# A two-layer attention and FFN kernel: new instruction orders on all engines, and a different split of the norms between ScalarE and VectorE

## The diff under test

- The second norm (hz) of chunk 1 goes from VectorE to ScalarE, and that of chunk 3 from ScalarE to VectorE: ScalarE has chunks 0 and 1, VectorE chunks 2 and 3. VectorE's norm is now one step for each tile.
- The integers of fc1 are converted on VectorE, not on GpSimd.
- GpSimd norms 3 tiles of layer 1, not 7, and does 17 splits of half rows, not 18; ScalarE and VectorE do the others.
- The lists of all engines, the tables of banks, and the order of the small products are new. The matrix products are the same; the dummy ones that fill the start are 13 + 5 + 2 + 1 + 5 steps where they were 14 + 5 + 2 + 1 + 3.

The diff, cut to the first part of each list:

```diff
...
-        LOWS_BY_POOL = (1, 1, 0, 2, 1, 0, 1, 0, 1, 2, 1, 1, 2, 2, 1, 2)
-        NORMS_BY_POOL = (0, 1, 0, 1, 0, 0, 1, 0, 1, 0, 0, 0, 1, 0, 1, 1)
-        HZ_BY_ACT = (0, 3)
+        LOWS_BY_POOL = (2, 1, 2, 0, 1, 0, 0, 0, 2, 1, 0, 1, 2, 2, 2, 1)
+        NORMS_BY_POOL = (0, 0, 0, 1, 0, 0, 0, 0, 0, 1, 1, 0, 0, 0, 0, 0)
+        HZ_BY_ACT = (0, 1)
...
@@ gpsimd
             wv_low()
             roots(0, slice(0, 1))
             roots(0, slice(1, 2))
-            fc1_integers()
             roots(1, slice(0, 2))
+            fc2_integers()
+            h_lo(0)
+            fc2_scales()
+            roots(2, slice(0, 2))
+            h_lo(1)
             half_bias()
-            h_lo(0)
+            roots(3, slice(0, 2))
             residual_of_ffn(0)
-            fc2_integers()
-            h_lo(1)
-            roots(2, slice(0, 2))
-            fc2_scales()
-            roots(3, slice(0, 2))
             residual_of_ffn(1)
+            row_lo(0, 0)
             row_lo(0, 1)
+            row_lo(1, 0)
             residual_of_ffn(2)
-            row_lo(1, 1)
             residual_of_ffn(3)
+            row_lo(2, 0)
+            row_lo(2, 1)
             residual(0)
-            row_lo(3, 0)
-            row_lo(3, 1)
             residual(1)
...
@@ scalar
             second_norm(0)
             x_hi(0)
             h_columns(0)
+            values_hi(0)
             k_hi(0)
-            values_hi(0)
+            second_norm(1)
             x_hi(1)
             h_columns(1)
+            hidden_rows(0, 0)
             k_hi(1)
+            hidden_rows(0, 1)
             values_hi(1)
-            hidden_rows(0, 0)
-            hidden_rows(0, 1)
             hidden_rows(0, 2)
             hidden_rows(0, 3)
             hidden_rows(1, 0)
@@ -897,216 +892,219 @@
             hidden_rows(1, 3)
             exp_table()
             exp(0)
+            exp(1)
             row_hi(0, 0)
             row_hi(0, 1)
-            exp(1)
+            row_hi(1, 0)
+            row_hi(1, 1)
             half_tanh(0)
-            row_hi(1, 0)
             exp(2)
-            row_hi(1, 1)
             row_hi(2, 0)
+            exp(3)
             row_hi(2, 1)
-            second_norm(3)
-            exp(3)
+            half_tanh(1)
+            x_hi(2)
             row_hi(3, 0)
             row_hi(3, 1)
+            x_hi(3)
+            k_hi(2)
             exp(4)
-            x_hi(2)
-            x_hi(3)
-            h_columns(2)
             exp(5)
             row_hi(4, 0)
-            k_hi(2)
             row_hi(4, 1)
+            h_columns(2)
+            h_columns(3)
             row_hi(5, 0)
-            half_tanh(1)
             row_hi(5, 1)
             exp(6)
+            k_hi(3)
             silu_table()
+            values_hi(2)
...
@@ vector
-            def second_norm(c):
+            def second_norm(c, i):
+                t = CT * c + i
                 dve.wait_ge(roots_ready, c + 2)
-                for t in range(c * CT, (c + 1) * CT):
-                    ins = v.tensor_scalar(hz[:, t, :], x_sb[:, t, :], mv[:, t, 0:1],
-                                          rs[:, 1, t:t + 1], ALU.subtract, ALU.mult)
-                ins.then_inc(hz_dve_ready, 1)
+                v.tensor_scalar(hz[:, t, :], x_sb[:, t, :], mv[:, t, 0:1], rs[:, 1, t:t + 1],
+                                ALU.subtract, ALU.mult).then_inc(hz_dve_ready, 1)
...
             moments(0)
             variances(0)
+            row_statistics(4)
             attention_weights_lo()
-            row_statistics(4)
             row_statistics(5)
             first_norm(0)
             first_norm(1)
@@ -1351,260 +1348,268 @@
             second_bias(0)
             row_statistics(6)
             row_statistics(7)
+            fc1_integers()
             moments(1)
+            variances(1)
             row_statistics(8)
-            variances(1)
             row_statistics(9)
             row_statistics(10)
+            x_lo(0)
             row_statistics(11)
-            x_lo(0)
             row_statistics(12)
-            row_statistics(13)
-            row_statistics(14)
-            row_statistics(15)
+            h_hi(0)
             first_norm(4)
             first_norm(5)
             first_norm(6)
             first_norm(7)
-            h_hi(0)
-            second_norm(1)
+            second_bias(1)
+            values_lo(0)
+            k_lo(0)
+            row_statistics(13)
+            row_statistics(14)
+            moments(2)
+            row_statistics(15)
             x_lo(1)
-            k_lo(0)
-            values_lo(0)
-            moments(2)
-            k_lo(1)
             moments(3)
-            values_lo(1)
             h_hi(1)
             variances(2)
+            variances(3)
+            k_lo(1)
+            values_lo(1)
             row_max(0)
             row_max(1)
-            variances(3)
+            second_norm(2, 0)
+            second_norm(2, 1)
+            second_norm(2, 2)
+            second_norm(2, 3)
+            second_norm(3, 0)
+            second_norm(3, 1)
+            second_norm(3, 2)
+            second_norm(3, 3)
             first_norm(8)
             first_norm(9)
             first_norm(10)
             first_norm(11)
-            second_norm(2)
-            ffn_out(0)
-            inverse(0)
-            row_lo(0, 0)
-            row_max(2)
-            twice_silu(0)
-            inverse(1)
-            second_bias(3)
             first_norm(12)
-            row_lo(1, 0)
             first_norm(13)
             first_norm(14)
             first_norm(15)
-            inverse(2)
+            inverse(0)
+            row_max(2)
+            ffn_out(0)
             row_max(3)
             row_max(4)
-            row_lo(2, 0)
-            row_lo(2, 1)
+            twice_silu(0)
+            inverse(1)
...
@@ tensor
                 else:
-                    pe.wait_ge(hz_dve_ready, HZ_BY_DVE.index(c) + 1)
+                    pe.wait_ge(hz_dve_ready, CT * (HZ_BY_DVE.index(c) + 1))
...
             keep_busy(4)
             attention_weights()
-            keep_busy(14)
+            keep_busy(13)
             x_columns(0)
             keep_busy(5)
             h_columns(0)
             keep_busy(2)
+            values(0)
             k_columns(0)
-            values(0)
             keep_busy(1)
             x_columns(1)
-            keep_busy(3)
+            keep_busy(5)
             h_columns(1)
-            k_columns(1)
-            values(1, (A_lo_ready, 1))
-            fc1(0, 0, (xt_lo_ready, 1))
-            fc1(0, 1, (h32_ready, 1))
-            logit(0, (v_lo_ready, 1), (xt_lo_ready, 2))
-            fc1(0, 2, (k_lo_ready, 1))
-            fc1(0, 3, (h32_ready, 2))
-            logit(1, (v_lo_ready, 2), (y_ready, 1))
-            fc1(1, 0, (k_lo_ready, 2))
-            fc1(1, 1, (y_ready, 2))
-            fc1(1, 2, (y_ready, 3))
+            fc1(0, 0)
+            k_columns(1, (A_lo_ready, 1))
+            fc1(0, 1, (xt_lo_ready, 1))
+            values(1, (h32_ready, 1))
+            fc1(0, 2, (v_lo_ready, 1))
+            fc1(0, 3, (k_lo_ready, 1))
+            logit(0, (h32_ready, 2), (y_ready, 1))
+            logit(1, (k_lo_ready, 2), (y_ready, 2))
+            fc1(1, 0, (xt_lo_ready, 2))
+            fc1(1, 1, (y_ready, 3))
+            fc1(1, 2, (v_lo_ready, 2))
             fc1(1, 3, (y_ready, 4))
             fc2(0, (y_ready, 5))
             logit(2, (y_ready, 7))
-            fc2(1, (y_ready, 8))
             logit(3, (exp_done, 1))
             logit(4, (exp_done, 2))
+            fc2(1, (y_ready, 8))
             logit(5, (exp_done, 3))
-            weighted(0, (gate0_ready, 1))
-            x_columns(2, (exp_done, 4))
+            x_columns(2, (gate0_ready, 1))
+            weighted(0, (exp_done, 4))
             x_columns(3, (exp_done, 4))
-            weighted(1, (o_read, 1))
-            h_columns(2, (exp_done, 5))
-            k_columns(2, (exp_done, 5))
...
```

More of the change, by code:

```diff
@@ L624, in _ @@
             layer1_high()
+            residual(3)
+            residual(4)
             layer1_low()
-            residual(5)
+            root(0)
             layer1_negated(wneg_hi, w1_hi, 2)
             layer1_negated(wneg_lo, w1_lo, 3)
-            root(0)
+            norm(3)
+            residual(5)
+            row_lo(8, 0)
+            row_lo(8, 1)
             residual(6)
-            row_lo(8, 1)
-            norm(1)
-            norm(3)
             row_lo(9, 0)
-            row_lo(9, 1)
             residual(7)
-            row_lo(10, 1)
+            expert_high(0)
             root(1)
@@ L641, in _ @@
             residual(9)
-            norm(6)
-            expert_high(0)
             expert_low(0)
+            expert_high(1)
             row_lo(12, 0)
             row_lo(12, 1)
-            expert_high(1)
-            residual(10)
+            expert_low(1)
             row_lo(13, 0)
             row_lo(13, 1)
-            expert_low(1)
             expert_high(2)
+            residual(10)
```

(298 more changed lines are left out.)

497 lines of the change are left out of this document (202 added, 295 removed).

## The program it belongs to

```python
x = L0_attn_x                        # (2, 1024, 128)
xn = layernorm(x)
q, k, v = xn @ Wq.T, xn @ Wk.T, xn @ Wv.T
s = softmax(q @ k.T) / sqrt(128) @ v                # over the 1024 tokens of a sequence
h = layernorm(xn) * gamma + beta
w1, w2 = (q1 - 128) * scales1, (q2 - 128) * scales2 # (128, 512), (512, 128)
g = silu(xn + 0.5 * (silu(h @ w1 + b1) @ w2 + b2))
x = x + s * g

xn = layernorm(x)
q, k, v = in_proj(xn)                # 16 heads of 8
s = out_proj(softmax(q @ k.T / sqrt(8)) @ v)        # over the first axis: 2 positions
w = softmax of the two largest of xn @ router, 0 for the other six experts
gate, up = minimum(xn @ Wg[e] + bg[e], 7), clip(xn @ Wu[e] + bu[e], -7, 7)
g = silu(sum over e of w[e] * (((up + 1) * gate * sigmoid(1.702 * gate)) @ down[e] + bd[e]))
return x + s * g
```

## The kernel as it stood

| | |
|---|---|
| median of 3 runs | 194.43 us (194.42 to 194.89) |
| profiled execution's own time | 194.36 us |
| its span in the trace | 192.6 us |
| TensorE matmul busy | 177.7 us, 92% |
| VectorE busy | 158.4 us, 82% |
| ScalarE busy | 148.3 us, 77% |
| GpSimd busy | 131.9 us, 68% |
| granted TensorE clock, mean | 0.994 of full speed |

### Its profile

The page is one execution under the profiler, slowest core; times in us unless marked ns, Lnnn a source line. Parts: engine busy times, 40 slices in busy tenths (PEclk is TensorE's granted clock), DMA queues, the critical chain, the costliest instruction groups (busy, mean ns, idle before and its releaser), DMA issues.

```text
span 192.6 us, 3849 instructions
## 1 busy us (share of the span) xinstructions
PE 177.7 (92%) x1208; PEld 108.5 (56%) x1208; DVE 158.4 (82%) x351; ACT 148.3 (77%) x259; POOL 131.9 (68%) x163
## 2 busy tenths in 40 slices
PE   5995999989899999897869999998999999999981
PEld 4994478576686869583565444453544444354430
DVE  1879997979794796699698997999988995899844
ACT  3264799979999995988877979688969899659830
POOL 1847595556299978697888998627750664999730
PEclk9999999999999999999999999999999999999997
DMA  6890002976952299859864431341452151323601
GB/s 195 243 358 31 3 0 54 139 126 125 167 108 57 45 173 112 117 123 149 160 118 136 142 109 54 134 143 36 132 159 66 54 158 62 93 72 141 211 33 54
DMA packets 41126, 22.12 MB, mean 115 GB/s; under 512 B 34762, under 2 KB 35314, under 8 KB 40978
## 3 DMA queue, kind: packets, MB, share of 16 engines
q1 hardware_dynamic: 40674, 21.40, 48.5%
q10 hardware_dynamic: 432, 0.47, 0.7%
HBM read 12.36 MB, written 1.11 MB: 70 GB/s over the span
## 4 chain that ended last, share of the span: by engine, by line
PE 53%; DMA 14%; ACT 14%; DVE 7%; issue 6%; SPq 4%; POOL 1%; ACTq 0%; DVEq 0%
PE PAIR L1780 14%; DMA pT_hi<-qk_hi 8%; PE PAIR L1642 8%; PE PAIR L1644 7%; PE PAIR L1643 7%; ACT probs L792 4%; SPq L334 4%; DMA pT_lo<-qk_lo 4%; ACT qk_hi L801 3%; PE PAIR L1659 3%; DMA w_sb<-w 2%; PE PAIR L1832 2%; DVE hz L1156 2%; PE PAIR L1733 2%; PE PAIR L1648 1%
## 5 line engine op out<-in xcount | busy, mean ns | idle before, releaser
L1780 PE MATMUL PAIR<-hT,down_sb 128*128 128x512 f32 x62 | 31.1, 598 | 0.5 <-DVE s_sb L1309 0.5
L563 POOL TENSOR_TENSOR qk_lo<-probs,qk_hi 128x512 f16<-128x512 f32 x18 | 21.3, 1196 | 11.5 <-ACT qk_hi L801 6.3
L571 POOL TENSOR_TENSOR hT<-yT,gate 128x512 f32<-128x512 f32 x16 | 20.3, 1276 | 10.1 <-PE PAIR L1780 8.0
L819 ACT ACTIVATE PAIR<-gate 128x512 f32<-128x512 f32 x32 | 18.8, 596 | 10.4 <-DVE gate L1294 10.0
L1733 PE MATMUL PAIR<-v_hi,pT_hi 128*128 128x128 f16 x128 | 22.2, 219 | 4.4 <-DMA pT_lo<-qk_lo 4.3
L1642 PE MATMUL PAIR<-x1T_hi,gup_hi 128*128 128x512 f16 x64 | 24.3, 380 | 0.0
L1644 PE MATMUL PAIR<-x1T_hi,gup_lo 128*128 128x512 f16 x64 | 24.3, 379 | 0.0
L1643 PE MATMUL PAIR<-x1T_lo,gup_hi 128*128 128x512 f16 x64 | 24.3, 379 | 0.0
L1294 DVE TENSOR_SCALAR gate<-PAIR,vecs_sb 128x512 f32<-128x512 f32 x32 | 23.2, 744 | 1.1 <-PE PAIR L1644 0.8
L1301 DVE SCALAR_TENSOR_TENSOR yT<-PAIR,gate 128x512 f32<-128x512 f32 x32 | 21.7, 688 | 2.8 <-ACT PAIR L819 1.0
L829 ACT ACTIVATE x_sb<-PAIR,up_room 128x512 f32<-128x512 f32 x32 | 21.2, 679 | 2.9 <-PE PAIR L1644 2.7
(11 more groups left out here) (212 smaller groups left out, 466.2 us busy)
## 6 DMA issues: line engine op xcount, KB each, us to landing
gate<-halved_dram SPq DMA_DIRECT2D x16, 256.0 KB, 3.2
x_sb<-halved_dram SPq DMA_DIRECT2D x16, 256.0 KB, 3.4
x_sb<-x SPq DMA_DIRECT2D x4, 256.0 KB, 4.1
gup_sb<-gup SPq DMA_DIRECT2D x1, 1024.0 KB
out<-hz SPq DMA_DIRECT2D x3, 256.0 KB, 3.7
down_sb<-down SPq DMA_DIRECT2D x1, 512.0 KB
w_sb<-w1s SPq DMA_DIRECT2D x1, 260.0 KB
q_sb<-q ACTq DMA_DIRECT2D x1, 256.0 KB, 5.3
```

Source lines behind the costliest of these rows:

```text
L563: g.tensor_tensor(prow_lo[j][:, r], probs[:, j, r], prow_hi[j][:, r], ALU.subtract).then_inc(row_lo_pool, 1)
L1780: mm(SUM_BANK[c], down_sb[:, e, :], actw[:, n % 2, :], start=(e == 0), stop=(e == EXPERTS - 1)).then_inc(down_done, 1)
```

## Timing with the edit

Faster: a run takes 1.0% less time than it did.

| | before | after |
|---|---|---|
| median of 20 runs each | 194.81 us | 193.81 us |
| lowest and highest | 193.73, 195.19 | 191.24, 195.84 |
| profiled execution's own time | 194.36 us | 192.17 us |
| its span in the trace | 192.6 us | 190.4 us |

The ratio after to before is 0.9897 (95% interval 0.9870 to 0.9923): about 1% faster, or 2 us.

A forecast was written before the change was run, and what follows sets the result against it. TensorE has no gap from 140 to 170 us, so time can come only from earlier gaps and the tail: 194.4 - 0.8 - 1.0 + about 0.3 for what won't reach the end = 192.9 us, range 190.8 to 195.2.

The forecast's parts named there:

- faster as the likelier side: Whole kernel: chance of faster 0.60, within 0.3% 0.13, slower 0.27.
- The bound: TensorE, 140 to 170 us: no gap, products unchanged; time can come only from gaps ahead of that and the tail.
- The start: Gap of 1.99 us near 17 us: hz of chunk 1 on ScalarE starts the FFN's first rows some 0.8 us earlier.
- its way to a slower kernel: VectorE's sixteen norms in a row, 5.4 us or more if slowed, delay exponentials and row transposes; 1.5 us lost gives 195.9.
- The layer 1 norms: Stage 80 to 110 us: most of four first norms leave GpSimd, worth 1 us of the 3.7 us gap.
- The order at nothing: Rest of the new order (banks, fills, expert sides): shifts waits both ways, nothing, give or take 2 us.
- The feared loss: Sixteen VectorE norms in a row before the third row maximum and first FFN output: 1.5 us lost gives 195.9 us.

The follow-up runs named there:

- the first four experiments: New order to 60 us, then old: 1.0; old to 61 us, then new: 0.9983; old order, second norms divided anew: 0.9970; changed kernel, second norms as before: 1.0065.

## Review

### Why the prediction of 192.9 us came out, and which of its steps did not

**The outcome.** The changed kernel takes 0.9897 of the time before (0.9870 to 0.9923), 192.8 us by the measured 194.81. 192.9 us, with faster as the likelier side, came out; over all executions the median is 193.81 us, a gain of half that size. None of the steps behind the number held wholly as it was put, and that their sum came out is in part luck.

**The main cause.** The gain comes from the two new divisions of work together with an order that uses them. With the norms of layer 1 divided as before (GpSimd seven tiles) in the new order, the kernel took 1.0130 of the time before (1.0085 to 1.0175); with the second norms given back to VectorE (chunk 1) and ScalarE (chunk 3) it took 1.0065 (1.0038 to 1.0092; a part of that may be the place that chunk 3's norm was given in ScalarE's list). Either one alone undone turns a gain of 1.0% into a loss. In the old order the new division of the second norms gave 0.3% (0.9970, 0.9939 to 1.0002), and the new order in its first 60 us alone or behind them alone gave 0 and 0.2% (1.0000, 0.9959 to 1.0041, and 0.9983, 0.9958 to 1.0008), with a seam between old and new that in the first case showed a new wait of 1.4 us. The order with both old divisions was not run, so its own share isn't known. In the profiled executions the 2.2 us of span are 1.1 us fewer of TensorE's busy time, 0.6 of it in the dummy products at the start, and about 1.1 us fewer of gaps: 0.9 us from 20 to 80, 0.5 from 80 to 110 and 0.5 from 110 to 140 us, less 0.2 in the first 20 and 0.5 at the end. How much each single move in the lists brings was not taken apart.

**The bound, right for the late part only.** The prediction said that TensorE has no gaps from 140 to 170 us and the same products after the change, so that time can come only from gaps ahead of that and from the tail. It was busy 30.00 of 30 us there, before and after. But half of the profiled gain, 1.1 of 2.2 us, is busy time, which the prediction had counted as fixed.

**The start, 0.8 us for hz of chunk 1: about right for that change alone, missed in this kernel.** The prediction moved VectorE's second norm of chunk 1 to ScalarE, which was to start at 14.76 us and be done at 16.7, not 17.44. With the second norms alone divided so, in the old order, TensorE's wait for hz fell from 2.0 to 0.8 us and the kernel gained about 0.6 us (the interval reaches from nothing to 1.2). In the changed kernel the wait moved: VectorE's four first norms of chunk 1 took 3.00 us, where they had taken 1.10, because GpSimd converted and scaled the fc2 weights at the same time, and TensorE waited 2.3 us for them. ScalarE itself waited 1.91 us for a small step of VectorE behind these norms, started at 15.41 us and had hz ready at 17.06. The prediction let the 3.24 us of the old second norm vanish with the move, and allowed for slowed norms only in its way to a slower kernel; the 3.24 us were the price of working beside GpSimd, and the new order made another group pay it. With GpSimd kept idle during the norms, they took 1.10 us again. The trace before held the warning: the same operation shows 340 ns at least and 1393 at most.

**The layer 1 norms, 1.0 us: right in direction, wrong in size.** The prediction took most of four norms to leave GpSimd between 80 and 110 us and priced that at 1 us of the stage's gap of 3.7. In that stage GpSimd lost one norm (two where it had three), and the gap fell by 0.5 us, from 3.7 to 3.2. Yet giving the norms back in the new order cost 2.4% (1.0130 against 0.9897), 4.5 us by the ratios and 3.3 between the traced executions. What counts is which step waits behind the norms: with them GpSimd delivers the last part of the experts' weights at 110.0 us and not at 106.5, and TensorE, which in the new order has come to them by 108.6, stands 1.4 us. TensorE also waited 0.6 us for one of GpSimd's norms and 0.9 us where it had been 0.4 for its weighting of the experts; 0.7 us of the 3.3 was there before any step that this change touches. What more the ratios show is open.

**The order at nothing: not borne out as a term of its own.** Of the parts that the runs could separate, none reaches 1% by itself, and undoing one costs more than the whole brought. Terms of such a plan don't add: the prediction's sum of 0.8 and 1.0 came out near the measured 2 us because one term fell short and the other was too small, which is luck.

**The feared loss did not come.** Sixteen norms in a row on VectorE took 5.6 us, near the 5.4 expected. The first FFN output behind them came at 32.3 us where it had come at 30.3, and the third exponential ended at 34.8 us (before 34.2); but the third row maximum came at 31.7 (before 32.4) and the fourth exponential at 37.7 (before 38.5), and from 20 to 80 us TensorE's gaps fell from 1.7 to 0.8 us. GpSimd was idle from 26.8 to 31.3 us, and of the sixteen only one was slow (1.31 us), among the eight on hz:

```profile
24.94 3.49 DVE L1154 TENSOR_SCALAR hz<-x_sb,mv,rs 128x128 f32<-128x128 f32 x8
28.36 2.13 DVE L1142 TENSOR_SCALAR xn<-x_sb,mv,rs 128x128 f32<-128x128 f32 x8
```

### What to carry to other kernels

Before moving work off an engine, ask whether its duration there is its own or that of a neighbour working at the same time: the spread between the smallest and largest duration of one operation tells it, and the neighbour's timeline names it. A new division of work and the order that uses it are one change; price the step that next waits behind the engine relieved, and not the engine's busy share. A microsecond won early on the busiest engine need not reach the end, so look at its next long gap. And before reading a difference of 1 us between two traces, compare them at a point that lies ahead of the edit: here the same first steps of two kernels came 1.0 us apart.

### What the runs showed of the hardware beyond what was expected

- Four VectorE norms of 128x128 float32 took 1.10 us beside an idle GpSimd, and 3.00 and 3.24 us beside its steps on 128x512. Beside its inverse square roots on 128x8 values they took 1.11 us. Four of ScalarE took 1.65 us in both cases.
- The integers of fc1 (128x512) took GpSimd 1.55 us and VectorE 0.41 us.
- After a gap of 2.4 us and about 1 us of work TensorE's granted clock fell to 0.50 for some 3.4 us in one kernel, and stayed at 1.00 in another after a gap of 2.6 us.
- Over their runs the mean granted clock was at or under 0.987 in 4 of 5 of the kernel that keeps GpSimd idle during VectorE's norms of chunk 1, in 13 of 20 of the changed kernel, in 11 of 46 of the kernel before beside the experiments, and in none of 12 of the old order with the second norms divided anew; where in those executions it fell, the records don't say.
- In the changed kernel the seven executions with a mean clock of 0.994 or more took 191.51 to 192.77 us, median 192.17; the thirteen at 0.986 or less had a median of 194.34, with one at 191.24. In the kernel before the like difference was 0.4 us on the chip of the first four experiments (195.1 against 194.7).
